# A two-layer transformer stack: keys of both cross attentions stacked by the TensorE, and the causal mask of the latent attention as a selection on the exponentials

### What does this kernel compute?

```python
# latent attention: 16 heads of 64
kv = (x @ w_kv_down) @ w_kv_up; q = x @ w_q
att = einsum('bqhd,bkhd->bhqk', q, k) * 64 ** -0.5
att = softmax(where(tril, att, -inf)); y = einsum('bhqk,bkhd->bqhd', att, v) @ w_out
# cross attentions: 16 heads of 16, 154 keys, a mask over (query, key)
q = heads(x @ Wq + bq); k = heads(ctx @ Wk + bk); v = heads(ctx @ Wv + bv)
out = softmax(where(mask, -big, q @ k.T / 4)) @ v @ Wo + bo
# in the fifth layer Wq, Wk, Wv are one 16 x 16 matrix for every head, without biases
```

### Which lines change?

In latent attention the mask product on the key-major scores goes. The Pool selects on the exponentials of each diagonal block instead (128 x 128, zero above the diagonal), twice per diagonal step, ahead of its sums, and the value products of those steps wait for it. The mask product of the rough scores stays. The sums' side uses move behind the value products of steps 1 and 9, and have 64 columns per head instead of 32. The weight `w_down` is loaded ahead of the channel-major x, on the SyncE's queue.

In both cross attentions the weights of the keys come from the host already stacked (three copies of each head's columns), so 8 products, one for each pair of heads, leave the stacked keys in PSUM; ScalarE writes them, VectorE overwrites the rows of the low part, and the bias holds the row of ones. Those 28 DMAs go. Queries come first in the prologue, half of the first maxima ahead of the second group's queries, and the values last. Clears move from the VectorE to the Pool.

```diff
+            sp.dma_start(core.w_down[:, :, :], d["L0_attn_w_kv_down"].rearrange("(k p) n -> p k n", p=P)).then_inc(core.w_down_loaded, 16)
             for g, loaded in enumerate(core.xT_loaded):
...
-        own = {1: [("row", 0)], 2: [("sum", 0)], 10: [("sum", 1)]}
+        own = {1: [("row", 0)]}
+        closing = {1: [("sum", 0)], 9: [("sum", 1)]}
         others = {0: PROJ[0:2], 1: PROJ[2:4], 2: FAR[0], 3: FAR[1] + FAR[2], 4: FAR[3] + FAR[4], 5: FAR[5], 6: FAR[6], 7: FAR[7],
                   8: [("row", 1), ("v", 0)], 9: NEAR[0] + [("v", 1)], 10: NEAR[1] + NEAR[2], 11: NEAR[3]}
-        return own.get(s, []) + ([] if last and half == B - 1 else others.get(s, []))
+        return own.get(s, []) + ([] if last and half == B - 1 else others.get(s, [])) + closing.get(s, [])
...
             def add(i, half, s, first, last):
                 g, j = unit(s)
-                if j == 0:
+                n = width(s)
+                slot = (HS * half + s) % (PR // 2) * 2
+                if j == 0 and g == 1:
                     return
                 done = ADDS * inverse_of(i, half) + ADDED[s] - adds(s)
                 pool.wait_ge(exp_done, 2 * NS * i + 2 * (HS * half + s) + 2)
-                n = width(s)
-                slot = (HS * half + s) % (PR // 2) * 2
+                if j >= QT * g:
+                    nc.gpsimd.tensor_tensor(began[:, :], core.minus_half[:, 0:1], core.minus_half[:, 0:1], ALU.add)
+                    for h in range(2):
+                        exps = pT[:, slot + h, 0:P]
+                        nc.gpsimd.affine_select(out=exps, in_=exps, compare_op=ALU.is_ge, fill=0.0, base=0, pattern=[[1, P]],
+                                                channel_multiplier=-1).then_inc(masked, 1)
+                    pool.wait_ge(masked, 2 * (2 * QT * inverse_of(i, half) + s - STEPS[0] + QT + 1))
+                if j == 0:
+                    return
...
                     nc.tensor.matmul(bank, k_high[:, h, keys], q_split[:, h, queries], start=True, stop=False)
-                    done = nc.tensor.matmul(bank, k_low[:, h, keys], q_shift[:, h, queries], start=False, stop=(j < QT * g))
-                    if j >= QT * g:
-                        done = nc.tensor.matmul(bank[:, 0:P], core.ident_bf[:, :], causal[:, 1, :], start=False, stop=True)
+                    done = nc.tensor.matmul(bank, k_low[:, h, keys], q_shift[:, h, queries], start=False, stop=True)
                     done.then_inc(t_done, 1)
...
             def values(i, at):
 
                 half = at // HS
                 pe.wait_ge(exp_done, 2 * NS * i + 2 * at + 4)
+                if at % HS >= STEPS[0] - QT:
+                    pe.wait_ge(masked, 2 * (2 * QT * inverse_of(i, half) + at % HS - STEPS[0] + QT + 2))
...
-                    for use, bank_at, n in numbered(i, at // HS, at % HS, last):
-                        side_use(i, at // HS, use, bank_at, n, first)
+                    uses = numbered(i, at // HS, at % HS, last)
+                    for use, bank_at, n in uses:
+                        if use[0] != "sum":
+                            side_use(i, at // HS, use, bank_at, n, first)
...
-    PROLOGUE = ([("keys", 0, m) for m in range(KT)] + [("queries", 0, m) for m in range(KT)]
-                + [("values", b, rest) for b in range(B) for rest in range(2)]
-                + [("queries", 1, m) for m in range(KT)] + natural(0) + [("rows", 0, None)])
+    FIRST = natural(0)
+    PROLOGUE = ([("queries", 0, m) for m in range(KT)] + [("keys", 0, p) for p in range(PAIRS)] + FIRST[:len(FIRST) // 2]
+                + [("queries", 1, m) for m in range(KT)] + FIRST[len(FIRST) // 2:] + [("rows", 0, None)]
+                + [("values", b, rest) for b in range(B) for rest in range(2)])
...
-            sp.wait_ge(n_free, AT["keys", 0, KT - 1] + 1)
-            sp.wait_ge(cleared, 1)
-            sp.wait_ge(setup, 1)
-            for par in range(2):
-                for m in range(KT):
-                    for at, part in ((0, high), (DH, high), (2 * DH, low)):
-                        r = par * P // 2 + at
-                        for b in range(B):
-                            sp.dma_start(ks[r:r + DH, b, m * HALF:(m + 1) * HALF, par * CTX:(par + 1) * CTX].bitcast(F32),
-                                         part[par * P // 2:(par + 1) * P // 2, m, b * CTX:(b + 1) * CTX].bitcast(F32)
-                                         ).then_inc(ks_loaded, 16)
-                r = par * P // 2 + ROW
-                for b in range(B):
-                    sp.dma_start(ks[r:r + 1, b, :, par * CTX:(par + 1) * CTX].bitcast(F32),
-                                 ones[:, b * CTX:(b + 1) * CTX]).then_inc(ks_loaded, 16)
...
+            for half in range(2):
+                nc.gpsimd.memset(qs[:, 0, half * HALF:(half + 1) * HALF, :].bitcast(F32), 0.0).then_inc(cleared, 1)
+                pool.wait_ge(cleared, half + 1)
+            for par in range(2):
+                nc.gpsimd.memset(ks[(1 - par) * P // 2:(2 - par) * P // 2, :, :, par * CTX:(par + 1) * CTX].bitcast(F32), 0.0
+                                 ).then_inc(cleared, 1)
+                pool.wait_ge(cleared, par + 3)
+            step.after(nc.gpsimd.memset(qs[:, 1, :, :].bitcast(F32), 0.0))
...
-                if what in ("keys", "queries"):
-                    if what == "queries" and g >= 2:
+                if what == "keys":
+                    parts = [a // HALF] if block_diagonal else list(range(KT))
+                    for k in parts:
+                        done = nc.tensor.matmul(bank[:, 0:B * CTX], w_k[:, k - parts[0], a, :],
+                                                core.ctxT[:, k, :, :].rearrange("p b n -> p (b n)"),
+                                                start=(k == parts[0]), stop=(k == parts[-1]))
+                elif what == "queries":
+                    if g >= 2:
                         for m in range(KT):
                             pe.wait_ge(qs_loaded[m], loads_upto(g - 1))
-                    elif what == "queries":
-                        pe.wait_ge(ks_loaded, KS_LOADS) if g == 0 else pe.wait_ge(qs_loaded[a], loads_upto(0))
-                    cols = slice(0, B * CTX) if what == "keys" else slice(0, BANK)
+                    elif g == 1:
+                        pe.wait_ge(qs_loaded[a], loads_upto(0))
...
-                if what == "queries" and g == 0:
-                    act.wait_ge(ks_loaded, KS_LOADS)
-                n = B * CTX if what == "keys" else BANK
-                if block_diagonal:
-                    done = nc.scalar.copy(high[:, a, 0:n], bank_of(use)[:, 0:n])
+                if what == "keys":
+                    for par in range(2):
+                        rows_of = slice(par * P // 2, (par + 1) * P // 2)
+                        done = nc.scalar.activation(ks[rows_of, :, a, par * CTX:(par + 1) * CTX],
+                                                    bank_of(use)[rows_of, 0:B * CTX].rearrange("p (b n) -> p b n", b=B),
+                                                    ACT.Identity, bias=bias_k[rows_of, a:a + 1])
...
-                if what in ("keys", "queries"):
+                if what == "keys":
                     dve.wait_ge(split_act, SPLITS.index(use) + 1)
-                    size = B * CTX if what == "keys" else BANK
+                    for par in range(2):
+                        r = par * P // 2 + 2 * DH
+                        stack = ks[r:r + DH, :, a, par * CTX:(par + 1) * CTX]
+                        done = nc.vector.scalar_tensor_tensor(
+                            stack, bank[r:r + DH, 0:B * CTX].rearrange("p (b n) -> p b n", b=B), bias_k[r:r + DH, a:a + 1],
+                            stack.bitcast(F32), ALU.add, ALU.subtract)
...
+    def stacked(by_head):
+        by_head = by_head.reshape(-1, HEADS // 2, 2, 1, DH)
+        whole = np.zeros(by_head.shape[:3] + (4, DH), by_head.dtype)
+        whole[:, :, :, 0:3] = by_head
+        return whole.reshape(-1, HEADS // 2, P)
```

More of the change, by code:

```diff
@@ L303, in latent_attention @@
         acc = sb("sums_by_key", [P, 2, 2, BANK])
-        sums = sb("sums", [2 * SUMS, S])
+        sums = sb("sums", [P, S])
         compact = sb("sums_compact", [2 * SUMS, S // SUMS])
@@ L438, in _ @@
                 step.after(nc.gpsimd.memset(q_shift[SPARE[h], h, :].bitcast(F32), 0.0))
[L439 to L443, removed]
+            step.after(nc.gpsimd.memset(causal32[:, :], 0.0))
+            step.after(nc.gpsimd.affine_select(out=causal32[:, :], in_=causal32[:, :], compare_op=ALU.is_ge, fill=NEG,
+                                               base=0, pattern=[[-1, P]], channel_multiplier=1))
+            step.after(nc.gpsimd.tensor_copy(causal[:, :], causal32[:, :]))
             def add(i, half, s, first, last):
                 g, j = unit(s)
-                if j == 0:
+                n = width(s)
+                slot = (HS * half + s) % (PR // 2) * 2
+                if j == 0 and g == 1:
                     return
@@ L456, in add @@
```

(70 more changed lines are left out.)

79 lines of the change are left out of this document (42 added, 37 removed).

### What did one profiled run look like?

How to read it: one execution, slowest core, us unless ns; L and a number is a source line. 1 busy time by engine, 2 the same in 40 slices (tenths; PEclk the granted TensorE clock), 3 DMA queues, 4 the chain that set the end, 5 groups by cost and what they waited for, 6 DMA issues and landing times. The chain is left out here.

```text
span 1823.1 us, 21071 instructions
## 1 busy us (share of the span) xinstructions
PE 1481.9 (81%) x6785; PEld 871.3 (48%) x6785; DVE 906.1 (50%) x1730; ACT 538.2 (30%) x983; POOL 594.5 (33%) x568
## 2 busy tenths in 40 slices
PE   6999999999999874899799887768359994099950
PEld 3555555555555662444456632224334544077740
DVE  4655565555554562555451369992645544021125
ACT  2444444454444320234332140004104341012200
POOL 3556665665566423000020105552500000600025
PEclk9999999999999896999899998788779997599985
DMA  3232122122212314521000000000252201224313
GB/s 85 64 87 50 44 55 51 42 47 53 51 37 71 116 45 74 134 37 19 1 1 0 1 0 0 0 1 0 91 75 37 37 1 53 102 94 145 109 58 109
DMA packets 77541, 94.69 MB, mean 52 GB/s; under 512 B 15570, under 2 KB 55075, under 8 KB 77219
## 3 DMA queue, kind: packets, MB, share of 16 engines
q1 hardware_dynamic: 73698, 85.05, 19.2%
q0 software_dynamic: 3072, 8.39, 1.5%
q10 hardware_dynamic: 704, 0.39, 0.1%
HBM read 44.95 MB, written 16.91 MB: 34 GB/s over the span
## 5 line engine op out<-in xcount | busy, mean ns | idle before, releaser
L692 ACT ACTIVATE x_tok<-mla_banks 128x512 f32<-128x512 f32 (+3 forms) x384 | 177.8, 490 | 303.8 <-PE mla_banks L591 161.5
L471 POOL TENSOR_TENSOR mla_sums_by_key<-mla_sums_by_key,x_tok 128x512 f32<-128x512 f32 (+3 forms) x256 | 227.7, 917 | 86.9 <-ACT x_tok L692 85.5
L180 POOL TENSOR_TENSOR ln_rstd<-ln_var_eps,minus_half 128x16 f32<-128x16 f32 x6 | 17.5, 2919 | 555.5 <-DVE ln_var_eps L171 555.5
L765 DVE TENSOR_REDUCE mla_part_max<-mla_banks 128x1 f32<-128x512 f32 (+3 forms) x256 | 133.8, 578 | 62.4 <-PE mla_banks L534 32.3
L588 PE MATMUL mla_banks<-mla_q_split,mla_k_high 128*128 128x512 f32 (+3 forms) x384 | 159.0, 415 | 0.0
L605 PE MATMUL mla_banks<-x_tok,mla_v_tok 128*64 128x512 f32 (+3 forms) x768 | 145.0, 498 | 0.6 <-ACT mla_y_chan L699 0.6
L589 PE MATMUL mla_banks<-mla_q_and_shift,mla_k_low_and_one 128*128 128x512 f32 (+3 forms) x384 | 133.2, 347 | 0.0
L1267 ACT ACTIVATE x_scratch<-x_banks 128x512 f32<-128x512 f32 x160 | 90.7, 600 | 143.4 <-PE x_banks L1196 108.5
L531 PE MATMUL mla_banks<-mla_k_high,mla_q_split 128*128 128x512 f32 (+3 forms) x384 | 127.3, 411 | 1.4 <-DVE mla_q_split L751 0.5
L1322 DVE TENSOR_REDUCE x_neg_max<-x_banks 128x2 f32<-128x308 f32 x256 | 105.8, 473 | 43.1 <-PE x_banks L1163 43.1
L1654 PE MATMUL gla_acc<-gla_q_state,gla_collect 128*128 128x512 f32 x128 | 84.2, 792 | 47.9 <-POOL gla_q_state L1730 47.9
(11 more groups left out here) (260 smaller groups left out, 2902.8 us busy)
## 6 DMA issues: line engine op xcount, KB each, us to landing
mla_k_high<-mla_k_high SPq DMA_DIRECT2D x64, 128.0 KB, 2.3
mla_q_and_shift<-mla_q_split SPq DMA_DIRECT2D x64, 128.0 KB, 2.3
mla_inv_sum<-mla_inverse_sums SPq DMA_DIRECT2D x32, 256.0 KB, 3.9
x_q_stack<-x_chan_high SPq DMA_DIRECT2D x64, 128.0 KB
moe_w<-in_moe_w SPq DMA_DIRECT2D x16, 512.0 KB, 5.7
rows_by_expert<-zeros SPq DMA_DIRECT2D x10, 512.0 KB, 4.2
moe_x_expert<-rows_by_expert SPq DMA_DIRECT2D x8, 640.0 KB, 5.0
results_by_expert<-moe_y_expert SPq DMA_DIRECT2D x8, 640.0 KB, 4.1
```

What stands on the lines that cost most here:

```text
L471: nc.gpsimd.tensor_tensor(so_far, before, pT[:, slot + h, 0:n], ALU.add).then_inc(add_done, 1)
L692: nc.scalar.activation(pT[:, c % PR, 0:n], ring_t[:, c % TR, 0:n], ACT.Exp).then_inc(exp_done, 1)
L765: nc.vector.tensor_reduce(dst, side_bank(at)[:, 0:size], AX, ALU.max, negate=True).then_inc(n_free, 1)
```

### How fast was the old version?

| what | value |
|---|---|
| time, median of 3 | 1824.03 us |
| the profiled execution: its own time, its span | 1824.85 us, 1823.1 us |
| PE busy | 1481.9 us (81%) |
| VectorE, ScalarE, Pool busy | 906.1 (50%), 538.2 (30%), 594.5 us (33%) |
| one half of latent attention, first score product to first score product | 330.65 to 366.68 us |
| mask products on the scores, L591 | x256, 230 ns each as modelled |
| second layer: prologue starts, first maxima product, first score product | 676.6, 726.2, 747.0 us |
| fifth layer: prologue starts, first maxima product | 1300.5, 1347.1 us |

### What was expected?

The prediction took the PE to set the pace in latent attention and the query and shift-row DMAs to bind the cross attentions' prologues. Gains of 19 + 25 + 22 + 4 = 70 us took 1824 to 1754 us, range 1735 to 1783.

### What happened to the run time?

The kernel now needs 2.4% less time.

The changed kernel takes 1780.12 us (median of four runs, 1777.99 to 1781.06) against 1823.87 us: a ratio of 0.9756, interval 0.9738 to 0.9773, 43.8 us faster. The profiled execution took 1781.06 us, its span is 1779.3 us.

What follows compares the result with a forecast made beforehand.

Steps and rivals of the forecast that it cites:

- the stall behind the Pool's queue: Latent attention: value products wait for selections queued on the Pool behind inverse sums and scaling; 0.7 to 1 us per half.
- the new place of the sums: Latent attention: sums moved behind value products; only the move behind the first output projection was counted, within about 4 us.
- the query DMAs: Cross attentions: once the key wait goes, these (15 us per group) and the shift rows behind them were to bind.
- The mask on the PE: Latent attention: each mask product costs 0.13 us, 2.1 us per half, 33 us over 16 halves; about 19 us stays gained.
- the rival: Latent attention: selections take 1.2 us each, the Pool binds at 41 us per half, 1854 us; chance of slower 0.03.
- The forecast's 4 us: Latent attention: gain from the early weight load and the sums moved behind the first output projection, about 4 us.
- first scores 25 and 22 us earlier: Cross attentions: without the wait for stacked keys, first scores come 25 us earlier in the second layer, 22 in the fifth.
- the writes of the keys: Cross attention prologue: 16 ScalarE and 16 VectorE writes of about 0.45 us, side by side, with query DMAs beneath.

### Why the time came out near the slow end of the range

The prediction was 1754 us in 1735 to 1783; measured were 1780.1 us. Its direction was right, and 43.8 of the 70 us forecast came. Three steps failed: the stall behind the Pool's queue was sized too small, the new place of the sums had no term, and in the cross attentions not the query DMAs bound but a collision of VectorE and Pool. The measured time lies 3 us inside the slow end of the range, and that is luck, as the sum below shows.

**The cause of the gain.** Two things carry it. The first is the 23.6 and 24.7 us that the PE used to stand in each cross attention until the keys had been stacked by 28 DMAs; these waits are gone, because the PE's products now leave the keys stacked. With the new order of the prologue this brought 15.1 and 10.4 us. With the old order put back the kernel took 1791.6 instead of 1780.1 us, so about 11 us of the gain belong to the order, which lets maxima and values run beneath the query DMAs, and some 14 us to the keys stacked without DMAs. The second is 19.2 us in latent attention. With the mask product put back on the PE 17.6 of them stayed: 3.6 us from an earlier start, 8.9 us over the fifteen distances between halves, and 5.1 us behind the last half's first key projection, where the last sum's product now stands between two output projections.

**The mask on the PE, priced at 0.13 us each and 33 us in all.** The mechanism was right and the size a little high. With the Pool's two scalings moved behind its last sums, a half took 33.72 us with selections; with the mask product put back it took 35.35 us. In the steady halves of either the PE waited for nothing, so the 16 products cost 1.63 us, 0.10 us each. The 0.13 us had been read from one place with 512 columns.

**The selections' stall, worked out as 0.7 to 1 us per half.** This step failed. The place was right: the Pool waits for the inverse sums, scales for 1.3 us and only then selects for steps 9 to 11 of a half's 12, while the value products stand. But the stall was 35.06 (the mean half of the changed kernel) less 33.72 (with both scalings put behind the last sums), 1.34 us per half, and it ate nearly all of the 1.63. A pair of selections took 0.84 us in the queue, with its leading instruction and its wait, against the 0.58 us of two bare ones. All 256 selections took 0.29 to 0.30 us each, so the rival, 1.2 us for one on live exponentials, didn't occur. The PE's list of waits shows 22.7 us on the selections, and 4.4 us with the scalings last, where the kernel took 1759.9 us. With the mask simply put back on the PE it took 1783.0 us: the move of the mask as made is worth 3 us in the kernel's time and 1.6 us at the first norm, not 19.

**The sums behind the value products, priced at nothing per half.** This was the term that I missed, and it hid the failure of the last. The forecast's 4 us held only the early weight and the last sum behind the first output projection, the two ends of the layer. In the steady state the new place gave 0.68 us per half (36.03 to 35.35 us with the mask on the PE in both), some 11 us by 16 halves. A sum with 64 columns behind value products with 64 columns adds no change of width, where in its old place, between products of 128 columns, it made two: from value products to a wide sum the PE takes 1.76 us, to a narrow one 1.87. Narrow sums in the new place gave 35.58 us, wide ones in the old place 36.10 us, so most of it is the place and 0.23 us the width. Four changes saved make about 0.4 us of the 0.75 us between places; the cause of the rest is open. The Trainium skill says in "TensorEngine Tiling (Array Packing)", section Key Properties, "Changing tiling mode (not just tile) drains the TensorE"; the traces agree in so far as each change costs 0.10 to 0.12 us; a drain itself is not seen in them. The early weight did what it should: the first key projection starts 3.9 us earlier (20.26 to 16.38 us), and 3.6 us with the mask back on the PE.

**The cross attentions, first scores 25 and 22 us earlier.** Counted from the norm before, they came 14.9 and 14.7 us earlier, and the layers shrank by 15.1 and 10.4 us. This step failed: what held the stage was not the query DMAs, as the prediction had it. In the new order the VectorE converts the second mask while the Pool adds the output bias to x. The conversion took 9.02 us instead of 1.2 and stopped the maxima, and the PE stood 10.1 us; in the fifth layer it took 6.02 us. With the bias sum held back until the masks are converted, the kernel took 1763.4 us (1758 to 1769 in four runs), and in the profiled one, of 1758.5 us, the first scores came 24.6 and 20.9 us earlier than before the change, close to the forecast. Even there the query DMAs hardly bound: the PE waited for them 1.6 us in the fifth layer's prologue, and 0.4 and 3.8 us for the shift rows behind them. In the fifth layer another 4.3 us went behind the first scores, at a lower granted clock (last section), and no run was made for that. The Trainium skill explains the collision in "SBUF — State Buffer", section Who interferes with whom: the VectorE's copies, casts and `tensor_scalar` may run in a mode that needs the port pair shared with the Pool; whoever starts first holds it for the whole instruction, and the reducing instruction never needs it. The traces agree on all three, though they show no ports: the conversion ends 1.1 us after the Pool's sum in either layer, eight casts took 8.16 us instead of 1.05 under the same sum when the order put them there, and the maxima beside it kept their 0.40 us. A smaller miss: the writes of the keys took 0.51 us on the ScalarE and 0.54 us on the VectorE, not 0.45.

**The sum.** Of the 26 us that are missing from the forecast, 21.5 us lie in the two cross attentions (9.9 and 11.6 us) and 3.8 us in latent attention, where some 17 us too much for the mask stand against some 14 us that had not been counted: 8.9 us between the halves, and 8.7 us at the two ends where 4 were forecast. The range held the time because the errors there had opposite signs. Without the uncounted 8.9 us the kernel would have stood near 1789 us, outside the range.

### What carries over to other kernels?

Before a job goes to an engine with time to spare, look at what stands in front of it in that engine's queue, and what that waits for; the share of busy time (here 38%) says nothing of it, and two scalings ahead of them, with the transfer that these wait for, made 16 cheap selections cost nearly as much as the products they replaced. When the order of a prologue changes, list which VectorE copies and conversions now fall beside a long Pool instruction, and move the Pool's. Put PE products of the same width next to each other.

### What did the runs show of the hardware?

- A `tensor_scalar` on the VectorE (128 x 2048, uint8 to bf16) takes 1.2 us alone and 9.0 us when it starts 0.9 us behind a Pool sum of 8.8 us; from int32 it takes 6.0 us when it starts 3.9 us behind it. Both end 1.1 us after the sum. Eight casts within SBUF behave alike (8.16 us instead of 1.05), reductions from PSUM do not (0.40 us each beside it).
- On the PE a change between 128, 64 and 32 columns of weights costs 0.10 to 0.12 us at the full clock (1.76 against 1.87 us, 0.16 against 0.04 us), and a short bf16 product between two f32 ones about 0.10 us (1.63 us for 16).
- The granted clock of the PE over the last 38 us of the second cross attention was 0.79 in the changed kernel. It was at the upper level, 2.4 GHz, up to 1455.4 us, with the PE busy for 20.6 of the 22.3 us before that, and at the lower one, 1.2 GHz, from there to the norm. Over the last 38 us of the layer it was 0.85 with the mask product put back on the PE and with the scalings last, 0.97 with the bias sum held back and with the old order of the prologue, and 1.00 before the change. From the first score product to the end of the layer the changed kernel took 151.6 us against 147.3 before, so the lower clock hides some 4 us of the change's gain in the fifth layer. Before and after:

```profile
1477.20:1515.20 38.00, 29.54 (x149) 15.12 (x145) 14.58 (x51) 12.57 (x24) 0.00 (x0) 1.00 0.00 1
1433.10:1471.10 38.00, 30.08 (x130) 15.76 (x128) 13.75 (x49) 10.13 (x19) 0.03 (x1) 0.79 0.00 0
```

(columns: stretch, us, then PE, PEld, DVE, ACT and POOL busy us with their instructions, granted clock, DMA share, GB/s). What the engine did otherwise before the clock fell wasn't found, and no run was made for it.
